# Second attention: the rotary halves of k and q projected from swapped weight columns instead of copied by ScalarE

## The chip, the cores and the metric

The kernel runs on all 8 cores of one Trainium2 chip, two cores to a sequence. Each core has a matrix engine (TensorE, PE in the profile, with PEld for its weight loads), VectorE (DVE), ScalarE (ACT), GpSimd (POOL) and a DMA-issuing engine (SyncE, SP). The metric is the device time in microseconds of the slowest core.

## The reference, cut to what matters

The program is two blocks of attention and feed-forward. The change lies in the second attention (L1), whose q and k are rotated by position before the scores:

```
def _rope(x, theta_base):
    ...
    x1, x2 = (x[..., :d // 2], x[..., d // 2:])
    return jnp.concatenate([x1 * cos - x2 * sin, x2 * cos + x1 * sin], axis=-1)
...
q = (x @ Wq).reshape(b, s, NHQ, HEAD_DIM).transpose(0, 2, 1, 3)    # 32 heads of 16
k = (x @ Wk).reshape(b, s, NHKV, HEAD_DIM).transpose(0, 2, 1, 3)   # 8 heads of 16
q = _rope(q, THETA)
k = _rope(k, THETA)
qg = q.reshape(b, NHKV, q_per_kv, s, HEAD_DIM)
scores = jnp.einsum('bkgqd,bkmd->bkgqm', qg, k) / np.sqrt(HEAD_DIM)
```

Causal mask, softmax, the product with v and the output projection follow. In the kernel the halves of the heads lie in blocks of 32 partitions, so that x2 stands for x1 when block b is exchanged with block b^1. A rotated tile is a * cos + swapped(a) * sin, with the sign in the sine table.

## The kernel before, in words

A core has all 512 tokens for k and v and 256 of its own for q. The block of the second attention starts behind a barrier of all engines at about 362.7 us. In it the order of every engine is written out by hand; engines meet at semaphores only.

**Ahead of the scores.** TensorE projects k (`project(0, 1)`, 12 matmuls of 512 columns: four slices of the 512 inputs, each as high x high, high x low and low x high halves), then q of head group 0 (12 of 256 columns), v (`project_v`, 48 of 128 columns) and q of group 1. ScalarE first splits two units of the coming feed-forward's weights into high halves (`side.act(act, -3, 0)`, L1709, four instructions), VectorE makes the low halves (`side.dve(dve, -4, 0)`, L1713, four instructions). ScalarE then evicts k from its bank (L583), copies the four 32-partition blocks again in exchanged order (`swap`, L592), and does the same for q. VectorE multiplies by cosine (L694), the swapped copy by sine (L696) and adds (L697). ScalarE rounds the sum to the high half (`high_k`, `high_q`, L615, L610), VectorE subtracts for the low half (`low`, L688). GpSimd meanwhile scales two other units of weights (L1700, eight instructions).

**Stacking.** When VectorE has the low halves of k and q, SyncE and ScalarE each issue 6 + 3 DMAs that put the halves into the layout of the scores (`stack`, L507 and L510). TensorE's first scores wait for them.

**The first score stage, s = -1.** Eight steps, each a pair of score matmuls with masks (L835, L821) in one of three pairs of banks. VectorE takes row maxima of each (`maxes`, L672). Between the steps TensorE projects q of groups 2 and 3 (`queries`, 4 matmuls a step), and at step n = 5 it transposes the first maxima (`max_t`, L883). VectorE splits them (`split_max`, L681, L682), and SyncE sends them (`rows`, L523) into the rows of the second kind of scores, `scores_t` (L849), on which ScalarE's exponentials (L646) work. `AT_QUERY` names the steps at which VectorE rotates q of groups 2 and 3 and ScalarE evicts and rounds them: n = 4 and n = 6.

**Stages s = 0 to 4.** Scores of group s + 1 and transposed scores of group s alternate over the three pairs; a pair is refilled when the maxima or the exponential have read it. Then comes the output projection and the last feed-forward.

## Time and profile before

| | |
|---|---|
| runs before | 537.23, 537.25, 560.44 us; median 537.25 |
| the profiled execution | 537.04 us |
| its slowest core (core 4) | span 535.0 us, mean granted TensorE clock 0.911 |
| the other cores | spans 526.8 to 533.5 us |
| busy on core 4 | PE 442.4, DVE 404.9, ACT 281.6, POOL 168.8 us |

The 2.04 us between the span and the execution's time are ahead of the first and behind the last instruction. The cores do not start the second attention together: on core 4 the first projection starts at 362.79 us, on core 6 at 355.33 us. Times below are those of core 4, from the start of its span. A row of a timeline gives when an instruction started, how long it took, and in square brackets how long its engine had been idle before it and who ended that.

### The profile page before, as it was taken

How to read it: one execution, taken by the hardware profiler on the slowest of the kernel's cores; microseconds unless marked ns; L12 is line 12 of the kernel's file. 1: busy time of each engine (PE TensorE's matmuls, PEld its weight loads, DVE VectorE, ACT ScalarE, POOL GpSimd, SP SyncE). 2: the span in 40 equal slices, each digit the busy share in tenths (PEclk: the TensorE clock that was granted, in tenths of full speed). 3: DMA queues.
4: the chain of work that ended last, by engine and by line, in shares of the span. 5: the costliest groups of instructions: out<-in, count | busy, mean ns of one | idle time of the engine just before them, and what ended most of it. 6: DMA issues, size and time to landing. Idle time of an engine off the chain costs nothing. (4 is left out here: it accounts for less than half of the span.)

```text
span 535.0 us, 11222 instructions; the slowest of 8 cores (526.8 to 535.0 us)
## 1 busy us (share of the span) xinstructions
PE 442.4 (83%) x4604; PEld 223.9 (42%) x4604; DVE 404.9 (76%) x709; ACT 281.6 (53%) x361; POOL 168.8 (32%) x197
## 2 busy tenths in 40 slices
PE   3597989879188999999999999786279778489996
PEld 2263333324053444444545444345135444235453
DVE  6779797886788988888988979666586776457555
ACT  3234565634277887779887764326255558021111
POOL 4601335484205321333322828347303122000000
PEclk9999597979688999999999999898776889879999
DMA  8932100022003011211006244204121420000000
GB/s 229 289 96 72 52 2 2 4 13 76 1 2 80 3 41 43 41 41 28 16 2 146 80 146 169 80 0 159 44 90 36 158 82 3 1 1 1 1 20 20
DMA packets 29139, 31.70 MB, mean 59 GB/s; under 512 B 12576, under 2 KB 18336, under 8 KB 29088
## 3 DMA queue, kind: packets, MB, share of 16 engines
q1 hardware_dynamic: 28080, 30.30, 19.7%
q10 hardware_dynamic: 1008, 0.69, 0.5%
q8 instruction: 36, 0.59, 0.5%
q14 instruction: 15, 0.12, 0.1%
HBM read 26.63 MB, written 0.52 MB: 51 GB/s over the span
## 5 line engine op out<-in xcount | busy, mean ns | idle before, releaser
L1171 ACT ACTIVATE mark_home<-nf_vn,nf_offset 128x1536 f16<-128x1536 f32 x70 | 106.9, 1568 | 2.8 <-PEq L513 2.0
L1161 DVE TENSOR_SCALAR mark_home<-nf_vn 128x1536 f16<-128x1536 f32 x95 | 102.8, 1091 | 2.2 <-PE score L1199 2.2
L672 DVE TENSOR_REDUCE a_Mx<-score 128x2 f32<-128x256 f32 (+2 forms) x96 | 79.5, 861 | 22.5 <-PE score L821 22.1
L646 ACT ACTIVATE a_PT<-score 128x1024 f32<-128x1024 f32 (+2 forms) x80 | 64.4, 810 | 58.3 <-PE score L849 37.2
L1194 PE MATMUL score<-mark_home,nf_diag 64*64 64x512 f16 x880 | 79.8, 391 | 15.9 <-DVE nf_dq L1329 11.4
L1199 PE MATMUL score<-mark_home,nf_diag 64*64 64x256 f16 x880 | 62.9, 273 | 0.0
L1194 PEld LDWEIGHTS score<-mark_home,nf_diag 64*64 64x64 f16 x880 | 26.4, 107 | 56.9 <-issue 35.9
L558 POOL TENSOR_SCALAR_AFFINE_SELECT a_PT<-a_PT 128x256 f32<-128x256 f32 x64 | 28.9, 470 | 42.9 <-ACT a_PT L646 42.5
L865 PE MATMUL turn<-a_PT,a_V 128*32 128x128 f32 (+5 forms) x512 | 40.0, 423 | 1.4 <-DVE a_msp L682 1.4
L1283 POOL TENSOR_TENSOR f_hT_lo<-f_xn,f_hT_hi 128x512 f16<-128x512 f32 x11 | 13.5, 1232 | 74.8 <-ACT f_hT_hi L1569 74.8
L1118 POOL TENSOR_TENSOR nf_vn<-row_home,nf_ra 128x1024 f32<-128x1024 f32 x11 | 22.3, 2027 | 35.2 <-DVE nf_ra L1076 18.8
L821 PE MATMUL score<-mask_q,ident_b 64*128 64x128 bf16 (+1 forms) x192 | 30.2, 244 | 0.0
L821 PE MATMUL score<-mask_q,ident_s 64*128 64x128 bf16 (+1 forms) x192 | 29.2, 244 | 0.0
L1824 ACT ACTIVATE f_sg<-score 128x512 f32<-128x512 f32 (+1 forms) x8 | 4.3, 544 | 46.0 <-PE score L1934 46.0
L1474 PE MATMUL turn<-f_xT_hi,f_w_gate 128*128 128x512 f16 x88 | 27.6, 397 | 0.0
L1199 PEld LDWEIGHTS score<-mark_home,nf_diag 64*64 64x64 f16 x880 | 26.6, 108 | 0.1
L849 PE MATMUL score<-mark_home 50*128 50x512 f16 (+3 forms) x128 | 19.6, 344 | 8.1 <-DVE a_Mx L672 4.6
L1474 PE MATMUL turn<-f_xT_hi,f_w_up 128*128 128x512 f16 x88 | 26.3, 380 | 0.0
L835 PE MATMUL score<-mark_home 48*128 48x128 f16 (+3 forms) x128 | 20.7, 337 | 3.1 <-DMA mark_home<-a_qs 1.9
L849 PE MATMUL score<-a_Qst,a_Kst 50*128 50x256 f16 (+3 forms) x128 | 13.7, 263 | 11.2 <-DVE a_Mx L672 4.6
L821 PEld LDWEIGHTS score<-mask_q,ident_s 64*128 64x128 bf16 x192 | 19.7, 107 | 7.4 <-issue 3.1
L1560 ACT ACTIVATE f_w_hi<-turn,nf_qscale 128x512 f16<-128x512 f32 x11 | 9.2, 841 | 24.6 <-PE turn L1456 24.6
(247 smaller groups left out, 1029.5 us busy)
## 6 DMA issues: line engine op xcount, KB each, us to landing
row_home<-in_w SPq DMA_DIRECT2D x22, 256.0 KB, 4.5
mark_home<-in_w SPq DMA_DIRECT2D x3, 1024.0 KB, 6.5
w_home<-in_w SPq DMA_DIRECT2D x4, 704.0 KB, 12.1
w_raw<-in_wqkv SPq DMA_DIRECT2D x4, 512.0 KB, 10.5
xres<-in_w SPq DMA_DIRECT2D x2, 1024.0 KB, 6.2
ao<-in_w SPq DMA_DIRECT2D x2, 1024.0 KB, 7.4
nf_vn<-in_wqkv SPq DMA_DIRECT2D x4, 384.0 KB, 9.1
mark_home<-a_qs SPq DMA_DIRECT2D x21, 64.0 KB, 2.6
```

What stands on the lines that cost most here:

```text
L558: ins = pool.affine_select(out=block, in_=block, compare_op=ALU.is_ge, fill=0.0, base=0, pattern=[[0, 2], [1, QSTEP]], channel_multiplier=-1)
L646: act.activation(PT[hh][:, :, chunk_at[c]:chunk_at[c] + chunk_n[c]], score[pair_of["T", s, hh, c]][:, :, 0:chunk_n[c]], ACT.Exp, scale=sca ...
L672: dve.tensor_reduce(Mx[:, u, :, e, qt], score[pair_of["S", g, hh, t]][:, :, s_at[qt]:s_at[qt] + KEYS * (qt + 1)], AX.X, ALU.max).then_inc( ...
L821: last = pe.matmul(to[:, f, at + lo:at + lo + n], rows[f][64 * f:64 * f + 64, :], tile[64 * f:64 * f + 64, of:of + n], start=False, stop=end)
L849: last = pe.matmul(to[:, f, at:at + N], Kst[g % NKG][rows, kslot_of(g, hh), kt * P:(kt + 1) * P], Qst[g ][rows, hh, kt * QSTEP:TQ], start= ...
L865: last = pe.matmul(to[at:at + 32, QSTEP * kt:TQ], V[:, g % NKG, kt, kv_of(g, f, 2 * u + e), :], PT[2 * u + e][:, f, pt_at[kt]:pt_at[kt] + ...
L1118: e.tensor_tensor(self.blocks(vn[:, 0:2 * D]), self.blocks(self.raw[i % len(self.raw)][:, :]), self.ra12[i % 2][:, :].unsqueeze(2).to_broa ...
L1161: dve.tensor_scalar(over[place % len(over)], unit.vn[i % 2][:, :], NF4_BOUNDS[k], first, ALU.is_le if k < ZERO else ALU.is_gt, ALU.mult).t ...
L1171: act.activation(signs[made % len(signs)], unit.vn[i % 2][:, :], ACT.Sign, scale=SIGN_LINES[n][0], bias=self.offset[:, n:n + 1]).then_inc( ...
L1194: prod = pe.matmul(bank[a][64 * j:64 * j + 64, :], self.diag[half, first + part, :], mask[half, j * D:(j + 1) * D], **ends)
L1199: prod = pe.matmul(bank[2 + a][64 * j:64 * j + 64, 0:D // 2], self.diag[half, first + part, :], mask[half, 2 * D + j * D // 2:2 * D + (j + ...
L1474: last = pe.matmul(to[:, :], w[:, part, k, :], xx[:, k, :], start=(k == 0 and n == 0), stop=(k == DT - 1 and n == 2))
```

## The change

TensorE now makes the swapped halves itself: `project_swapped` repeats a projection with the weight columns in exchanged blocks, as four matmuls of 32 output columns in place of one of 128, each into its own 32 partitions. The products of k and of q of groups 0 and 1 go to three score banks not yet in use, those of groups 2 and 3 to the two alternating banks. VectorE reads both products from the banks and multiplies them by 1/64 and the table in one instruction each (`scalar_tensor_tensor`), then adds as before. ScalarE evicts neither k nor q. The splitting of the two weight units moves on both engines from the head of the block to behind the rounding of q of group 1. In the stage s = -1 the matmuls between the scores are 6, 6, 6, 6, 0, 0, 12, 12 (for a swapped projection, groups of four), the transpose of the first maxima stands ahead of them, and q of group 3 is rotated behind step n = 7. The first attention has `rope is None` and keeps its order.

```diff
-                AT_QUERY = (NCH + 2, SUB - 2)
+                AT_QUERY = (NCH + 2, SUB - 2 if rope is None else SUB - 1)
...
-                uses += [("q", 2), ("q", 3), ("tm", 0, 0)]
+                if rope is None:
+                    uses += [("q", 2), ("q", 3), ("tm", 0, 0)]
+                else:
+                    uses += [("q", 2), ("qw", 2), ("tm", 0, 0), ("q", 3), ("qw", 3)]
...
+                if rope is not None:
+                    x_of.update({("kw", 0): bank[0], ("qw", 0): bank[1], ("qw", 1): bank[2]})
...
+                    if kind in ("q", "qw"):
+                        return (s_qe, g + 1) if rope is None else (s_qrot, 2 * g + (1 if kind == "q" else 2))
                     if kind == "k":
-                        return (s_ke, g + 1) if rope is None else (s_ksw, 4 * (g + 1))
+                        return (s_ke, g + 1) if rope is None else (s_krot, 2 * g + 1)
...
-                        def swap(use, dst, s_out, n):
-
-                            src = x_of[use]
-                            for b in range(4):
-                                act.activation(dst[32 * b:32 * b + 32, :], src[32 * (b ^ 1):32 * (b ^ 1) + 32, 0:n], ACT.Copy,
-                                               scale=1.0 / WS).then_inc(s_out, 1)
...
                         def evac_q(g):
-                            wait(act, s_qd, g - 1)
-                            evac(("q", g), q32[g % 2], s_qp, s_qe, 0, TQ)
-                            if rope is not None:
-                                swap(("q", g), qsw[g % 2], s_qsw, TQ)
+                            if rope is None:
+                                wait(act, s_qd, g - 1)
+                                evac(("q", g), q32[g % 2], s_qp, s_qe, 0, TQ)
 
                         def evac_k(g):
-                            wait(act, s_kd, g)
-                            evac(("k", g), k32, s_kp, s_ke, NG, T)
-                            if rope is not None:
-                                swap(("k", g), ksw, s_ksw, T)
+                            if rope is None:
+                                wait(act, s_kd, g)
+                                evac(("k", g), k32, s_kp, s_ke, NG, T)
...
-                        side.act(act, -3, 0)
...
                         high_q(1)
+                        side.act(act, -3, 0)
...
-                        def rotate(g, s_e, s_sw, s_rot, s_out, a, sw, cos_t, sin_t):
+                        def rotate(kind, g, s_p, s_wp, s_rot, s_out, a, sw, cos_t, sin_t, n):
 
                             link = Chain(dve, s_rot, 2 * g)
-                            dve.wait_ge(s_e, g + 1)
-                            link(dve.tensor_tensor(a[:, :], a[:, :], cos_t[:, :], ALU.mult), False)
-                            dve.wait_ge(s_sw, 4 * (g + 1))
-                            link(dve.tensor_tensor(sw[:, :], sw[:, :], sin_t[:, :], ALU.mult))
+                            dve.wait_ge(s_p, g + 1)
+                            link(dve.scalar_tensor_tensor(out=a[:, :], in0=x_of[kind, g][:, 0:n], scalar=1.0 / WS, in1=cos_t[:, :],
+                                                          op0=ALU.mult, op1=ALU.mult), False)
+                            dve.wait_ge(s_wp, g + 1)
+                            link(dve.scalar_tensor_tensor(out=sw[:, :], in0=x_of[kind + "w", g][:, 0:n], scalar=1.0 / WS, in1=sin_t[:, :],
+                                                          op0=ALU.mult, op1=ALU.mult))
                             dve.tensor_tensor(a[:, :], a[:, :], sw[:, :], ALU.add).then_inc(s_out, 1)
...
                         def rotate_q(g):
                             if rope is not None:
-                                rotate(g, s_qe, s_qsw, s_qrot, s_q32, q32[g % 2], qsw[g % 2], cos_q, sin_q)
+                                wait(dve, s_qd, g - 1)
+                                rotate("q", g, s_qp, s_qwp, s_qrot, s_q32, q32[g % 2], qsw[g % 2], cos_q, sin_q, TQ)
...
-                        side.dve(dve, -4, 0)
+                        if rope is None:
+                            side.dve(dve, -4, 0)
...
                             second_low()
+                            side.dve(dve, -4, 0)
...
+                        def project_swapped(g, part):
+
+                            to = enter(("kw" if part else "qw", g))
+                            n = T if part else TQ
+                            x_hi, x_lo = (xT_hi, xT_lo) if part else (xq_hi, xq_lo)
+                            for k in range(DT):
+                                for i, (w, xx) in enumerate(((wh, x_hi), (wh, x_lo), (wl, x_hi))):
+                                    for b in range(4):
+                                        at = part * D + g * P + 32 * (b ^ 1)
+                                        last = pe.matmul(to[32 * b:32 * b + 32, 0:n], w[:, k, at:at + 32], xx[:, k, :],
+                                                         start=(k == 0 and i == 0), stop=(k == DT - 1 and i == 2))
+                                    if k == DT - 1 and i == 2:
+                                        last.then_inc(s_kwp if part else s_qwp, 1)
                                     yield
...
-                            q = itertools.chain(project(2, 0), project(3, 0))
+                            if rope is None:
+                                q = itertools.chain(project(2, 0), project(3, 0))
+                                steps = [3] * SUB
+                            else:
+                                q = itertools.chain(project(2, 0), project_swapped(2, 0), project(3, 0), project_swapped(3, 0))
+                                steps = [6, 6, 6, 6, 0, 0, 12, 12]
                             for n in range(SUB):
-                                do(q, 3 if NCH == 3 else 4)
-                                if n == AT_BACK:
+                                if n == AT_BACK and rope is not None:
+                                    max_t(0, 0)
+                                do(q, steps[n])
+                                if n == AT_BACK and rope is None:
                                     max_t(0, 0)
                                 yield
...
                             do(project(0, 1))
+                            do(project_swapped(0, 1))
                             do(project(0, 0))
+                            do(project_swapped(0, 0))
                         for i in range(NKG):
                             do(project_v(i))
                         do(project(1, 0))
                         if NKG > 1:
                             do(project(1, 1))
+                        else:
+                            do(project_swapped(1, 0))
+                            pe.wait_ge(s_qrot, 4)
```


ScalarE, head of the block, before (`w_home` and `mark_home` are the weight units, `a_ksw` and `a_qsw` the swapped copies, `a_ks` and `a_qs` the rounded halves, `a_Kst` and `a_Qst` the stacked ones):

```order
L1709 ACTIVATE w_home<-mark_home 128x512 [waits dq_w] x2
L1709 ACTIVATE mark_home<-mark_home 128x1024 [waits dq_lo,dq_w] x2
L583 ACTIVATE a_k<-turn 128x512 [waits a_kp]
L592 ACTIVATE a_ksw<-turn 32x512 x4
L583 ACTIVATE a_q_0<-turn 128x256 [waits a_qp]
L592 ACTIVATE a_qsw<-turn 32x256 x4
L615 ACTIVATE a_ks<-a_k 128x512 [waits a_k32]
L610 ACTIVATE a_qs<-a_q_0 128x256 [waits a_q32]
L507 DMA a_Kst<-a_ks 16x2x512 [waits a_kd,a_init]
L507 DMA a_Kst<-a_ks 16x2x512 x5
L510 DMA a_Qst<-a_qs 16x4x256 [waits a_qd]
L510 DMA a_Qst<-a_qs 16x4x256 x2
```

and now:

```order
L607 ACTIVATE a_ks<-a_k 128x512 [waits a_k32]
L602 ACTIVATE a_qs<-a_q_0 128x256 [waits a_q32]
L511 DMA a_Kst<-a_ks 16x2x512 [waits a_kd,a_init]
L511 DMA a_Kst<-a_ks 16x2x512 x5
L514 DMA a_Qst<-a_qs 16x4x256 [waits a_qd]
L514 DMA a_Qst<-a_qs 16x4x256 x2
L602 ACTIVATE a_qs<-a_q_1 128x256 [waits a_q32]
L1733 ACTIVATE w_home<-mark_home 128x512 [waits dq_w] x2
L1733 ACTIVATE mark_home<-mark_home 128x1024 [waits dq_lo,dq_w] x2
L602 ACTIVATE a_qs<-a_q_0 128x256 [waits a_q32]
L602 ACTIVATE a_qs<-a_q_1 128x256 [waits a_q32]
L638 ACT_TABLE_LOAD
```

Ten of these instructions are gone, and the two rows of weight splitting now stand behind the stacking DMAs and the rounding of q of group 1.

VectorE, head of the block, before:

```order
L1713 SCALAR_TENSOR_TENSOR w_home<-mark_home,w_home 128x512 [waits dq_hi,s_rope]
L1713 SCALAR_TENSOR_TENSOR w_home<-mark_home,w_home 128x512 [waits dq_hi]
L1713 SCALAR_TENSOR_TENSOR mark_home<-mark_home 128x1024 [waits dq_hi] x2
L694 TENSOR_TENSOR a_k<-a_k,ao 128x512 [waits a_ke]
L696 TENSOR_TENSOR a_ksw<-a_ksw,ao 128x512 [waits a_ksw_d]
L697 TENSOR_TENSOR a_k<-a_k,a_ksw 128x512 [waits a_krot]
L694 TENSOR_TENSOR a_q_0<-a_q_0,rope 128x256 [waits a_qe]
L696 TENSOR_TENSOR a_qsw<-a_qsw,rope 128x256 [waits a_qsw_d]
L697 TENSOR_TENSOR a_q_0<-a_q_0,a_qsw 128x256 [waits a_qrot]
L688 TENSOR_TENSOR a_ks<-a_k,a_ks 128x512 [waits a_kb]
L688 TENSOR_TENSOR a_qs<-a_q_0,a_qs 128x256 [waits a_qb]
```

and now, as far as the first maxima:

```order
L691 TENSOR_TENSOR a_q_0<-a_q_0,a_qsw 128x256 [waits a_qrot]
L680 TENSOR_TENSOR a_ks<-a_k,a_ks 128x512 [waits a_kb]
L680 TENSOR_TENSOR a_qs<-a_q_0,a_qs 128x256 [waits a_qb]
L710 TENSOR_SCALAR a_V<-turn 128x32x16 [waits a_vp]
L686 SCALAR_TENSOR_TENSOR a_q_1<-turn,rope 128x256 [waits a_qp]
L689 SCALAR_TENSOR_TENSOR a_qsw<-score,rope 128x256 [waits a_qwp]
L691 TENSOR_TENSOR a_q_1<-a_q_1,a_qsw 128x256 [waits a_qrot]
L680 TENSOR_TENSOR a_qs<-a_q_1,a_qs 128x256 [waits a_qb]
L1737 SCALAR_TENSOR_TENSOR w_home<-mark_home,w_home 128x512 [waits dq_hi] x2
L1737 SCALAR_TENSOR_TENSOR mark_home<-mark_home 128x1024 [waits dq_hi] x2
L664 TENSOR_REDUCE a_Mx<-score 128x2 [waits a_sc] x5
L686 SCALAR_TENSOR_TENSOR a_q_0<-turn,rope 128x256 [waits a_qp,a_qd]
```

The four splitting instructions (here L1737) stand directly ahead of the maxima (L664) now; the rotation opens the block, reading the banks `turn` and `score`.

## Rows read from the trace of the kernel before

**Rows 1.** Windows: busy us (x instructions) per engine, granted clock, DMA share, GB/s.

```profile
386.00:398.00 12.00, 8.95 (x79) 4.38 (x78) 10.33 (x19) 5.25 (x14) 0.85 (x2) 0.78 0.07 18
398.00:410.40 12.40, 11.31 (x156) 6.61 (x152) 7.59 (x13) 6.18 (x8) 4.51 (x5) 0.50 0.39 119
```

**Rows 2.** Timeline of PE: start, duration, instruction, idle before with its releaser.

```profile
362.79 0.38 PE L796 MATMUL turn<-xT_hi,wqkv_hi 128*128 128x512 f16 x1 [1.12 <-PEq L1253]
...
365.38 0.27 PE L796 MATMUL turn<-xq_hi,wqkv_hi 128*128 128x256 f16 x1
...
369.88 0.29 PE L810 MATMUL turn<-wqkv_hi,xT_hi 128*128 128x128 f16 x1 [3.03 <-ACT a_ksw L592]
...
374.11 0.27 PE L796 MATMUL turn<-xq_hi,wqkv_hi 128*128 128x256 f16 x1
...
385.42 0.40 PE L835 MATMUL score<-a_Kst,a_Qst 48*128 48x256 f16 x2 [9.84 <-DMA a_Qst<-a_qs]
```

**Rows 3.** Timeline of ScalarE (ACT), same columns.

```profile
362.77 1.15 ACT L1709 ACTIVATE w_home<-mark_home 128x512 f16<-128x512 f32 x2 [0.46 <-PEq L1253]
364.89 2.00 ACT L1709 ACTIVATE mark_home<-mark_home 128x1024 f16<-128x1024 f32 x2 [0.97 <-DVE w_home L1713]
366.80 0.58 ACT L583 ACTIVATE a_k<-turn 128x512 f32<-128x512 f32 x1
...
377.90 3.79 ACTq L507 DMA_DIRECT2D a_Kst<-a_ks  x6
381.74 1.89 ACTq L510 DMA_DIRECT2D a_Qst<-a_qs  x3
...
397.32 0.42 ACT L610 ACTIVATE a_qs<-a_q 128x256 f16<-128x256 f32 x1 [0.95 <-DVE a_q L697]
397.75 1.28 ACT L646 ACT_TABLE_LOAD   x1
399.05 0.92 ACT L646 ACTIVATE a_PT<-score 128x896 f32<-128x896 f32 x1
```

**Rows 4.** Timeline of VectorE (DVE), same columns.

```profile
358.50 0.68 DVE L300 TENSOR_TENSOR xT_lo<-score,xT_hi 128x512 f16<-128x512 f32 x1
...
365.98 2.36 DVE L1713 SCALAR_TENSOR_TENSOR mark_home<-mark_home 128x1024 f16<-128x1024 f32 x2 [1.18 <-ACT mark_home L1709]
...
371.42 1.41 DVE L697 TENSOR_TENSOR a_k<-a_k,a_ksw 128x512 f32<-128x512 f32 x1
...
375.22 1.15 DVE L697 TENSOR_TENSOR a_q<-a_q,a_qsw 128x256 f32<-128x256 f32 x1
376.29 1.52 DVE L688 TENSOR_TENSOR a_ks<-a_k,a_ks 128x512 f16<-128x512 f32 x1
...
387.39 1.84 DVE L672 TENSOR_REDUCE a_Mx<-score 128x2 f32<-128x512 f32 x2
```

**Rows 5.** Timeline of GpSimd (POOL), same columns.

```profile
357.26 2.22 POOL L1700 TENSOR_TENSOR mark_home<-mark_home,dq_s 128x512 f32<-128x512 f32 x2
...
368.41 5.32 POOL L1700 TENSOR_TENSOR xres<-xres,dq_s 128x512 f32<-128x512 f32 x4 [1.35 <-DMA xres<-in_w]
373.69 5.02 POOL L1700 TENSOR_TENSOR ao<-ao,dq_s 128x512 f32<-128x512 f32 x4
```

**Rows 6.** Timeline of PE: matmuls on parts of the array, two earlier and later stretches.

```profile
130.55 0.28 PE L1199 MATMUL score<-mark_home,nf_diag 64*64 64x256 f16 x4
...
407.61 1.72 PE L865 MATMUL turn<-a_PT,a_V 128*32 128x256 f32 x16
```

**Rows 7.** Groups by line, VectorE, 386 to 398 us: count, busy us, mean ns.

```profile
L672 DVE TENSOR_REDUCE a_Mx<-score 128x2 f32<-128x512 f32 (+1 forms) x8 | 7.5, 952 | 1.1 <-PE score L821 1.1
...
L696 DVE TENSOR_TENSOR a_qsw<-a_qsw,rope 128x256 f32<-128x256 f32 x3 | 1.3, 419 | 1.2 <-ACT a_qsw L592 1.2
```

**Rows 8.** Timeline of PE around the first transposed scores.

```profile
397.81 0.40 PE L849 MATMUL score<-a_Qst,a_Kst 50*128 50x256 f16 x2 [2.15 <-DMA a_Qst<-a_msp]
...
400.02 0.40 PE L835 MATMUL score<-a_Kst,a_Qst 48*128 48x256 f16 x2
```

17 lines of the change are left out of this document (6 added, 11 removed).

## Prediction, made before the changed kernel ran

> **What bounds the kernel now.** The windows came first. From 386 to 398 us, the score stage s = -1, VectorE is busy 10.33 of 12 us, TensorE 8.95, ScalarE 5.25. From 398 to 410.4 us, the stage s = 0, TensorE is busy 11.31 of 12.4 us at a granted clock of 0.50, the 1.2 GHz level [rows 1]. So the change's stage is VectorE's, and the next is TensorE's at the low clock. Then the timelines, engine by engine. TensorE projects k from 362.79 and q from 365.38 us, and has nothing to do for 3.03 us until ScalarE's swapped copy of k frees the bank; ahead of the first scores at 385.42 us it is idle for 9.84 us, until the last stacking DMA lands [rows 2]. ScalarE splits weights until 366.89 us, evicts k at 366.80 only, and issues nine DMAs from 377.90 to 383.63 us [rows 3]. They start when VectorE has the low half of k, 376.29 + 1.52 = 377.81 us [rows 4]. So one chain leads to the first scores: ScalarE's splitting, its evictions and copies, VectorE's rotations, the low half of k, the DMAs. A second chain leads out of the stage: VectorE's maxima from 387.39 us [rows 4], the rotation of q of group 3, its rounding at 397.32, the load of ScalarE's table, the first exponential at 399.05 us [rows 3]. The reader should see that the exponential starts when ScalarE has come to it, not when its scores have: these start at 397.81 us [rows 8]. Behind it TensorE waits: its next scores on that pair of banks start at 400.02 us [rows 8], 0.05 us after the exponential's end at 399.97.
>
> **The head, part by part.** Gone are ScalarE's evictions and copies and the four splittings in front of them. New on TensorE are five swapped projections: one of k (12 groups of four matmuls of 512 columns), four of q (12 groups of 256). What a group costs is the open price. Four matmuls of 64 x 64 tiles and 256 columns took 0.28 us together, from the first one's start to the last one's end [rows 6], as long as one ordinary one of 256 columns, 0.27 us [rows 2]: parts of the array work side by side. In the tiles of 32 columns, float32, 16 matmuls took 1.72 us, 0.108 us each [rows 6], in the stretch of the low clock. The bounds of a group of 256 columns are thus one ordinary matmul's spacing, half of (365.38 - 362.79) / 12 = 0.216 us, so 0.108 us, and four times as much, 0.43 us. I take the lower one, since the first row has q's number of columns and its type. Swapped k then takes 2.6 us, swapped q 1.3.
>
> The Trainium skill (TensorE: Matmul & The Clock Gate, section Wait — 56ns, not 53.3ns?) speaks against that: with hardware decoding off, the sequencer spends about 62 ns on each matmul. By it swapped k would take an estimated 3.0 us and swapped q 3.0, the low half of k would come 2.1 us later than below, and the sum would be about 538.0 us. The four matmuls in 0.28 us [rows 6] do not agree with it.
>
> TensorE: k until 365.4, swapped k 368.0, q 369.3, swapped q 370.6 us. v no longer waits for a copy; its 48 matmuls took 374.11 - 369.88 = 4.23 us with a part at the low clock [rows 2], at most that again, so q of group 1 and its swapped form are done by 377.5.
>
> VectorE: an operation that reads a bank took 0.68 us at 512 columns, the one at 358.50 [rows 4], while GpSimd multiplied, from 357.26 for 2.22 us [rows 5]; with both inputs in SBUF it took 1.41 and 1.52 at 512 and 1.15 at 256 columns [rows 4] while GpSimd worked, until 378.71 us [rows 5], against 0.42 later [rows 7]. The two multiplications read banks now, the sum and the low half do not. So k: first product at 365.7, second 368.2 to 368.9, sum until 370.3. q: products until 370.8 and 371.3, sum 1.15, until 372.4. Low half of k 1.52, until **373.9 us**, against 377.81. ScalarE's rounding of k (0.6 us or less) lies beside the products of q. Upper bound: were the bank-reading operations of q held up too, at 1.15 to 1.26, it would be 375.5; lower bound, nothing held up, 371.9.
>
> The DMAs keep their number. First scores come 385.42 - 377.81 = 7.6 us behind the low half: at **381.5 us, 3.9 us earlier**.
>
> **What takes it back.** ScalarE issues DMAs until 373.9 + 5.8 = 379.7 us, then rounds q of group 1 (0.42) and only then splits the two weight units; VectorE's halves of that work stand directly ahead of its first maxima. The two engines feed each other there: from 362.77 us to 365.98 + 2.36 = 368.34 the eight instructions took 5.57 us [rows 3, 4]. That was beside the projections; now it is on the path. First maxima: 380.2 + 5.6 = **385.8 us, 1.6 us earlier** than 387.39. ScalarE's seven idle microseconds at the block's head hide nothing of it, since the order there puts DMAs first.
>
> In the stage VectorE took 9.9 us from the first maxima to the end of the rotation of q of group 3 (397.29 us), of which 1.1 us idle [rows 7]. The rotation's operations stay 0.42 us each, whether from a bank or not. New ahead of its end are the maxima of step n = 7, 1.2 us (the pair of forms takes 1.84 [rows 4]). TensorE's lead of 4.3 us on the first maxima takes most of the idle time away; I keep 0.3. So 9.9 - 1.1 + 1.2 + 0.3 = 10.3 us, ending at 396.1. Rounding 0.42, table 1.28, small gaps: the first exponential at **397.9 us, 1.15 us earlier**. The whole from low half of k to exponential is 24.0 us now, against 21.2 before.
>
> TensorE in this stage has 24 groups more, 2.6 us at the full clock, about 3.5 with the first part at the low one. Its stage of 10.2 us (from 385.42 to where its last wait begins, 397.81 - 2.15 = 395.66 [rows 2, 8]) becomes 13.7 from 381.5: 395.2 us, just when the rotation of group 3 wants its swapped product. That cover is thin: each microsecond beyond it is one for the exponential. The maxima's rows go out about 2 us earlier, so the first transposed scores and the scores behind them are not late; the pair freed by the exponential is. GpSimd's low halves of groups 2 and 3 and SyncE's stacking of group 1 follow the same times and have several microseconds until they are needed.
>
> **The sum.** 1.15 us reach the exponential; the scores of the group behind it, which hang on the maxima, could come up to 1.7 us earlier. TensorE bounds from there [rows 1], with the same work, so the lead is carried to the end. I take 1.4: 537.04 - 1.4 = **535.6 us** on the profiled execution, which is 0.21 us below the median of the runs; I leave the number as it is. About 2% is what a measurement of this kernel can tell from no change; this is 0.3%.
>
> **The rivals.**
> - *Small matmuls are not small* (slower). Were a group to cost 0.43 us [rows 6], swapped q of group 0 would be ready at 377.1, the low half of k at 379.6, and in the stage 24 groups would add 10.4 us to TensorE: 387.2 + 10.2 + 10.4 = 407.8, exponential near 409.7, 10.7 us later: 547.7 us. It decides from about 0.13 us a group on. Against it: four in 0.28 us. Chance 0.06.
> - *The splitting costs more than the head gives.* The exponential comes 24.0 us behind the low half of k; from 375.05 us on there is no gain. With q's products held up by GpSimd (375.5) and half a microsecond to one of TensorE's lateness in the stage, 537.5 to 538.5, say 538.0 us. For it: GpSimd begins at 368.41 us [rows 5], in the middle of the rotations. The skill's 62 ns lead to the same time. Chance 0.18.
> - *The clock.* The stage s = 0 runs at 0.50 although TensorE is busy [rows 1]; before it TensorE stood still for 2.15 us [rows 8]. If the shorter waits there keep 2.4 GHz, TensorE's 11.3 us shrink, VectorE's 7.6 and the exponentials bound, and about 2.5 us more go: 533.1 us. Against it: the wait behind the exponential stays. Chance 0.12.
> - *Nothing arrives.* Less than 0.4 us of the lead reaches the end, since another core or a later wait decides: 537.0 us. Cores start this block up to 7 us apart, but the slowest one starts last, so the head is on its path. Chance 0.10.
>
> **How the numbers follow.** Forecast 0.54. The range 533.2 to 538.6 takes in forecast, second and fourth rival and the near half of the third: about 0.85, less a little for its edges. Faster by over 2% would be below 526.5, where no case reaches: 0.01. Slower by over 2% is above 548: most of the first rival's case, 0.05. Within: 0.94.
>
> **What would show it.** Right: swapped k in about 2.6 us; products of k and q at 0.7 and 0.4 us beside a busy GpSimd; low half of k near 373.9; first scores near 381.5; four weight splittings of VectorE directly before the first maxima near 385.8; exponential near 397.9 behind its table load. Times of another core are to be taken from its first projection: low half + 11.1, scores + 18.7, maxima + 23.0, exponential + 35.1 us; before these were 15.0, 22.6, 24.6 and 36.3. Wrong: groups spaced well over 0.11 us at the full clock, TensorE instead of VectorE last in the stage, or a clock other than 0.50 in the stage s = 0.

## The result and the profile after

The changed kernel took a median of 537.12 us (534.72 to 540.13, 20 runs), the kernel before on the same chip 540.4 us (536.91 to 582.83, 20 runs): a ratio of 0.996, with a 95% interval of 0.994 to 0.9979. It is faster by 0.4%, some 2.2 us. The kernel before had a median of 537.25 us in its first three runs and of 540.4 us in twenty, so times in us don't compare across the two sets; the ratio does. Ratios here and below leave out slow executions, in which the cores of a die show a lower clock; among these twenty there are five of the kernel before (551 to 583 us) and none of the changed kernel. The head of the page of the kernel after, slowest core (core 2):

```profile
span 536.1 us, 11678 instructions; the slowest of 8 cores (525.2 to 536.1 us)
## 1 busy us (share of the span) xinstructions
PE 452.1 (84%) x4844; PEld 228.7 (43%) x4844; DVE 402.4 (75%) x709; ACT 270.6 (50%) x336; POOL 169.0 (32%) x197
```

On the slowest core of each kernel's profile TensorE works 9.7 us more than before, ScalarE 11.0 us less, VectorE 2.5 us less. The table has the marks of the block, each the mean over the eight cores of one profiled execution, in us from the core's first projection of k. "Next block" is its first transpose.

| | low half of k | first scores | first maxima | first exponential | next block |
|---|---|---|---|---|---|
| before | 15.14 | 22.66 | 24.66 | 36.39 | 104.45 |
| predicted (core 4's before: 15.0, 22.6, 24.6, 36.3) | 11.1 | 18.7 | 23.0 | 35.1 | |
| after | 12.69 | 20.54 | 24.45 | 35.98 | 102.99 |
| after, cores 0, 1, 5 | 11.4 | 19.1 | 23.0 | 34.5 | 101.0 |
| after, the other five | 13.5 | 21.4 | 25.4 | 36.9 | 104.2 |

The eight cores fall into two kinds, and the three of one kind come within 0.6 us of the forecast at every mark. What divides them shows in TensorE's timeline at the head of the block. First core 0, then core 2:

```profile
358.65 0.38 PE L793 MATMUL turn<-xT_hi,wqkv_hi 128*128 128x512 f16 x1 [1.12 <-PEq L1277]
358.86 0.38 PE L793 MATMUL turn<-xT_lo,wqkv_hi 128*128 128x512 f16 x1
```

```profile
365.62 0.58 PE L793 MATMUL turn<-xT_hi,wqkv_hi 128*128 128x512 f16 x1 [1.12 <-PEq L1277]
366.00 0.63 PE L793 MATMUL turn<-xT_lo,wqkv_hi 128*128 128x512 f16 x1
...
370.26 0.63 PE L793 MATMUL turn<-xT_hi,wqkv_lo 128*128 128x512 f16 x1
370.82 0.40 PE L808 MATMUL score<-xT_hi,wqkv_hi 128*32 128x512 f16 x4
371.06 0.38 PE L808 MATMUL score<-xT_lo,wqkv_hi 128*32 128x512 f16 x4
...
374.95 0.29 PE L808 MATMUL score<-xq_hi,wqkv_hi 128*32 128x256 f16 x4
375.06 0.28 PE L808 MATMUL score<-xq_lo,wqkv_hi 128*32 128x256 f16 x4
```

On core 2 the twelve matmuls of k stand 0.43 us apart, at 1.2 GHz (granted clock 0.50), on core 0 0.216 us, at 2.4 GHz (1.00). The k of core 2 takes 5.2 us instead of 2.6. Its swapped form is at the full clock again: each group of four matmuls of 512 columns takes 0.216 us, each of 256 columns 0.11 us. VectorE on core 2, from the first product:

```profile
371.00 0.69 DVE L686 SCALAR_TENSOR_TENSOR a_k<-turn,ao 128x512 f32<-128x512 f32 x1 [7.52 <-PE turn L793]
373.66 0.69 DVE L689 SCALAR_TENSOR_TENSOR a_ksw<-score,ao 128x512 f32<-128x512 f32 x1 [1.97 <-PE score L808]
374.38 1.10 DVE L691 TENSOR_TENSOR a_k<-a_k,a_ksw 128x512 f32<-128x512 f32 x1
...
377.59 1.52 DVE L680 TENSOR_TENSOR a_ks<-a_k,a_ks 128x512 f16<-128x512 f32 x1
...
386.09 1.29 DVE L1737 SCALAR_TENSOR_TENSOR w_home<-mark_home,w_home 128x512 f16<-128x512 f32 x2
388.57 2.36 DVE L1737 SCALAR_TENSOR_TENSOR mark_home<-mark_home 128x1024 f16<-128x1024 f32 x2 [1.19 <-ACT mark_home L1733]
390.85 4.14 DVE L664 TENSOR_REDUCE a_Mx<-score 128x2 f32<-128x512 f32 x5
```

It waits for TensorE where it waited for ScalarE before. The splitting now stands straight before the maxima, whose first five follow without a gap; before they began at 387.39 us of core 4 behind their scores [rows 4]. Now the end of the stage, ScalarE and then TensorE on the same core:

```profile
400.63 0.42 ACT L602 ACTIVATE a_qs<-a_q 128x256 f16<-128x256 f32 x1 [4.07 <-DVE a_q L691]
401.06 1.28 ACT L638 ACT_TABLE_LOAD   x1
402.36 0.92 ACT L638 ACTIVATE a_PT<-score 128x896 f32<-128x896 f32 x1
```

```profile
395.37 0.27 PE L895 MATMUL turn<-ident,a_Mx 128*8 128x128 f32 x1 [0.81 <-DVE a_q L686]
...
400.00 0.28 PE L861 MATMUL score<-a_Qst,a_Kst 50*128 50x256 f16 x2 [0.26 <-DMA a_Qst<-a_msp]
...
403.33 0.28 PE L847 MATMUL score<-a_Kst,a_Qst 48*128 48x256 f16 x2 [1.70 <-ACT a_PT L638]
```

The chain is the one foretold: rotation of q of group 3, its rounding, the table, the exponential. But TensorE came to the transposed scores after a wait of 0.26 us instead of 2.15 [rows 8]. Windows of both stages, the twelve us before the exponential's chain and 12.4 us around it, which answer to [rows 1]:

```profile
388.60:400.60 12.00, 10.93 (x179) 6.51 (x177) 11.90 (x19) 1.30 (x2) 0.67 (x1) 0.89 0.10 18
400.60:413.00 12.40, 10.21 (x166) 5.79 (x165) 8.22 (x12) 7.49 (x11) 4.71 (x5) 0.72 0.37 114
```

VectorE is busy 11.90 of 12 us in s = -1. In s = 0 TensorE is busy 10.21 instead of 11.31 us, at a granted clock of 0.72 instead of 0.50: it spends more of the stage at 2.4 GHz. (Core 4, the one of [rows 1], has 0.72 as well.) Over the eight cores the 12.4 us behind the first exponential ran at 0.52 before and 0.70 after, and from the exponential to the next block it took 68.06 us before, 67.01 after. So of the 1.46 us by which the next block starts earlier, 0.41 were there at the exponential and 1.05 came behind it. They go together with the clock of this stage: the ninth exponential starts 11.2 to 12.0 us behind the first on the seven cores at 0.72, 13.6 us on core 6, which has 0.59, and 13.0 to 13.2 us on all eight cores of the kernel before, at 0.50 to 0.54. Behind this stage the cores differ again: two of the seven, cores 3 and 4, need 67.9 and 68.8 us to the next block. From the next block on the means are 66.84 and 67.39 us. Single cores take either about 66.3 or about 67.8 us there, in both kernels, so in one execution each this difference says nothing.

### The profile page after: what moved, and what is told of

It is laid out like the page before. It is cut to its first block and busy times, and to the rows that moved or that the text cites. A ratio compares the mean times of both kernels' runs of the same rounds, so it can differ in the third digit from the quotient of the medians.

```text
span 536.1 us, 11678 instructions; the slowest of 8 cores (525.2 to 536.1 us)
## 1 busy us (share of the span) xinstructions
PE 452.1 (84%) x4844; PEld 228.7 (43%) x4844; DVE 402.4 (75%) x709; ACT 270.6 (50%) x336; POOL 169.0 (32%) x197
## 5 line engine op out<-in xcount | busy, mean ns | idle before, releaser
L664 DVE TENSOR_REDUCE a_Mx<-score 128x2 f32<-128x256 f32 (+2 forms) x96 | 79.2, 861 | 21.4 <-PE score L833 21.1
L1218 PE MATMUL score<-mark_home,nf_diag 64*64 64x512 f16 x880 | 79.9, 391 | 15.9 <-DVE nf_dq L1353 11.4
L1307 POOL TENSOR_TENSOR f_hT_lo<-f_xn,f_hT_hi 128x512 f16<-128x512 f32 x11 | 13.1, 1194 | 75.3 <-ACT f_hT_hi L1593 75.3
L1724 POOL TENSOR_TENSOR mark_home<-mark_home,dq_s 128x512 f32<-128x512 f32 x14 | 19.9, 1449 | 10.7 <-DMA mark_home<-in_w 10.7
L1584 ACT ACTIVATE f_w_hi<-turn,nf_qscale 128x512 f16<-128x512 f32 x11 | 9.3, 842 | 24.6 <-PE turn L1480 24.6
## 6 DMA issues: line engine op xcount, KB each, us to landing
w_home<-in_w SPq DMA_DIRECT2D x4, 704.0 KB, 12.8
```

Source lines behind the costliest of these rows:

```text
L664: dve.tensor_reduce(Mx[:, u, :, e, qt], score[pair_of["S", g, hh, t]][:, :, s_at[qt]:s_at[qt] + KEYS * (qt + 1)], AX.X, ALU.max).then_inc( ...
L1218: prod = pe.matmul(bank[a][64 * j:64 * j + 64, :], self.diag[half, first + part, :], mask[half, j * D:(j + 1) * D], **ends)
```

## The experiments

All ratios are to the kernel before on the same chip, with their 95% interval. Marks are means over eight cores of one profiled execution, as above. The runs stand in three groups of four, each group on a chip of its own: splitting at the head, both warm heads and the move; the two with q of group 2 early, table and GpSimd; and the four of the pieces together. Marks have no such reference to the kernel before, so a small difference of marks between groups counts for less than one within a group. The ratios of the warm head, of the move alone and of the first and the last of the pieces together rest on three executions each.

### The splitting at the head again

The changed kernel, with the four weight splittings where they had been:

```diff
+                        side.act(act, -3, 0)
                         if NKG > 1:
                             evac_q(0)
...
                         high_q(1)
-                        side.act(act, -3, 0)
```

and likewise `side.dve(dve, -4, 0)` ahead of `rotate_k(0)`.

> The changed kernel with the splitting of the two weight units put back at the head of the block on ScalarE and VectorE; all else as changed. Theory (the swapped projection shortens the chain to the low half of k, and the splitting behind the stacking gives part of it back): VectorE's rotation starts up to 2.7 us later where the projection of k ran at 2.4 GHz and hardly later where it ran at 1.2 GHz, since the splitting (5.6 us) lies beside the projections; the low half of k comes 0 to 1.5 us later than with the change, but the first maxima follow the first scores by about 1 us instead of 3.9, and the first exponential is then set by TensorE's stage. Counted from each core's first projection: low half +12.7 to +13.7, first maxima +21.5 to +22.5 (change 24.5 on average), first exponential +34 to +35.5 (change 36.0). Ratio to the kernel before 0.992 to 0.996. Rival (the place of the splitting does not matter, or its old place holds up the rotation more than its new place the maxima): first exponential at +36.5 or later, ratio 0.997 to 1.002.

Ratio 0.9964 (0.9938 to 0.9991), the change's own. The first scores come at +20.47, the first maxima at +21.20, 3.3 us earlier than in the change, and the first exponential at +36.02 us, where it was (36.05 without cores 0 and 1, whose granted clock was 0.89 over the whole execution). The theory had it at +34 to +35.5, the rival at +36.5 or later: neither was right. The swapped projections without the move thus have the whole gain of the change. VectorE on core 7 from the first maxima, then all engines in that stretch:

```profile
378.33 0.69 DVE L664 TENSOR_REDUCE a_Mx<-score 128x2 f32<-128x512 f32 x1 [1.70 <-PE score L831]
380.60 1.23 DVE L664 TENSOR_REDUCE a_Mx<-score 128x2 f32<-128x1024 f32 x1 [1.57 <-PE score L831]
382.63 0.69 DVE L664 TENSOR_REDUCE a_Mx<-score 128x2 f32<-128x512 f32 x1 [0.81 <-PE score L831]
383.97 1.84 DVE L664 TENSOR_REDUCE a_Mx<-score 128x2 f32<-128x1024 f32 x2 [0.64 <-PE score L831]
```

```profile
377.60:385.00 7.40, 7.40 (x92) 4.01 (x94) 3.64 (x4) 0.00 (x0) 0.00 (x0) 0.65 0.11 29
```

TensorE is busy all 7.40 us, at 0.65, and VectorE half of them: it waits for scores, since the projections of q of group 2 and their swapped form stand between them. So the stage may have two chains of about equal length: VectorE's splitting with its maxima, and TensorE's scores with 24 matmuls and 24 swapped groups between them, in part at the low clock. To take away the one gives nothing. The next two runs try this.

### q of group 2 ahead of the first scores

Into TensorE's wait for the stacking DMAs, once in the change as it is, once with the splitting at the head:

```diff
+                            do(project(2, 0))
+                            do(project_swapped(2, 0))
                             pe.wait_ge(s_qrot, 4)
...
-                                steps = [6, 6, 6, 6, 0, 0, 12, 12]
+                                steps = [0, 0, 0, 0, 0, 0, 12, 12]
```

> The changed kernel with both projections of q of group 2 made before the first scores, where TensorE waits 5 us for the stacking DMAs, instead of between the scores of the first stage; the splitting stays ahead of the first maxima. Putting the splitting first (first maxima 3.3 us earlier) left the first exponential 15.5 us behind the first scores, as with the change (15.4). Theory now: two chains of about equal length bound the first stage, TensorE's (scores with 24 groups between them, at the low clock for the first four steps) and VectorE's (splitting, then maxima and rotations back to back). Removing TensorE's alone moves the first exponential by 0.5 us or less: it stays 15.0 to 15.4 us behind the first scores. Rival (TensorE's work alone bounds the stage): 13.5 us or less. Time: 0 to 0.5 us below the change, ratio 0.993 to 0.996.

Ratio 0.9995 (0.997 to 1.002), where 0.993 to 0.996 was expected. The theory had the direction wrong: it expected 15.0 to 15.4 us from first scores to first exponential, and it took 17.2, against 15.4 in the change. TensorE on core 1 shows how:

```profile
383.91 0.31 PE L847 MATMUL score<-a_Kst,a_Qst 48*128 48x256 f16 x2 [1.19 <-DMA a_Qst<-a_qs]
...
388.53 0.61 PE L847 MATMUL score<-a_Kst,a_Qst 48*128 48x512 f16 x2 [3.33 <-DVE a_Mx L664]
...
392.32 0.37 PE L895 MATMUL turn<-ident,a_Mx 128*8 128x128 f32 x1 [1.13 <-DVE a_q L686]
```

With nothing to project between the scores it stands still for 3.33 us, until VectorE, still splitting, has taken the first maxima. Behind that the scores of 512 columns take 0.61 us, at 1.2 GHz; in the change they take 0.61 us at first and 0.39 from 5.5 us behind the first scores on (core 2). The granted clock from first scores to first exponential was 0.70 on the mean, against 0.87 in the change. The chip is not the reason: the two runs below on the same chip, whose stages keep these projections, had 0.85 and 0.86. So the work that filled those waits went with a higher clock.

> Both: the splitting at the head of the block and both projections of q of group 2 before the first scores. Theory (two equal chains): only now the stage gets shorter. First maxima 0.8 us behind the first scores, then VectorE's 10.2 us of work to the end of the rotation of group 3, rounding and table load 1.75: first exponential 12.7 to 13.5 us behind the first scores instead of 15.5, and 33 to 33.8 us behind the first projection on average; ratio 0.989 to 0.993. Rival (something else sets the stage's length, such as the rows' DMAs or q of group 3): 14.5 us or more, ratio 0.994 or more.

Ratio 0.9919 (0.989 to 0.9949), exponential at +33.87 us, 13.29 behind the first scores. With both chains cut the exponential comes 2.1 us before the change's; the one cut alone gave nothing, the other alone lost 2.2. The mean is where two equal chains put it, 12.7 to 13.5 us. By core it is 12.0 us on the two that kept a granted clock of 0.96 to 1.00 in the stage, and 12.4 to 14.6 us on the six at 0.65 to 0.87, while VectorE is busy 11.4 to 11.6 us on all eight. VectorE's work is thus the lower bound now, and the clock adds to it.

### The clock at the head

Ten matmuls of 512 columns, whose results nobody reads, in the waits of the block before:

```diff
+                        keep(7)
                         next_input(QT - 1)
+                        keep(3)
```

> The changed kernel with ten extra matmuls of 512 columns in the tail of the first feed-forward, 7 while TensorE waits for the last normalised tile and 3 behind its last product; their product is read by nobody. Theory: with ScalarE's splitting gone from the head, the projection of k is on the path, and the clock at which it runs counts: in the profile of the change the low half of k comes 11.3 to 11.6 us behind the first projection on the three cores at 2.4 GHz and 12.9 to 13.8 us on the five at 1.2 GHz. If the extra matmuls keep the high clock, all cores come to +11.3 to +11.6 and the first exponential to +34.4 to +34.7; ratio to the kernel before 0.991 to 0.994. Rival (the clock at the head is covered by later waits, or the extra matmuls do not keep it): ratio as the change, 0.995 to 0.997.

Ratio 0.9913 (0.9872 to 0.9953). All eight cores project k at 2.4 GHz; the low half comes at +11.30 to +11.55, the exponential at +34.84 on the mean. What the five slow cores of the change lack is thus the clock of their first matmuls. The ratio's interval overlaps that of the change; the marks show the gain, 1.1 us at the exponential and 1.5 us at the next block (101.45 instead of 102.99).

> The kernel before with the same ten extra matmuls. Theory: there ScalarE splits weights for 4 us beside the projection of k, so the head's clock is nearly covered: low half of k moves by 0.5 us at most on cores whose head ran at 1.2 GHz (15.2 to 15.9 us against 14.5 to 15.0), ratio 0.998 to 1.0. Rival (the high clock at the head helps either kernel alike): ratio 0.995 to 0.997.

The same edit in the kernel before: 0.9981 (0.9953 to 1.0008), low half at +14.64 against 15.14, exponential at +35.89 against 36.39. There ScalarE's splitting covers most of it: the first eviction started when it was through, 4.0 us behind the first projection [rows 2, 3], where k is done after 2.6 us at the full clock and after 5.2 at the half. In the kernel before the four cores with a slow head had the low half at 15.5, the others at 14.8, 0.65 us apart; in the change it is 2.0. The ratio was forecast right (0.998 to 1.0), and with its interval reaching over 1 it shows no clear gain.

### Only the move of the splitting

The kernel before, with nothing but the move:

```diff
-                        side.act(act, -3, 0)
...
                         high_q(1)
+                        side.act(act, -3, 0)
```

and VectorE's part likewise.

> The kernel before with only the splitting moved as in the change (behind the rounding of q of group 1 on ScalarE, ahead of the first maxima on VectorE); ScalarE still evicts and copies. Theory: low half of k up to 1.9 us earlier (+13.1 instead of 15.0 where the head is at 2.4 GHz, no earlier at 1.2 GHz), but the first maxima come 11.9 us behind it instead of 9.6, and the first exponential 0.4 us later or more, so the move alone loses: ratio 1.0 to 1.004. Rival (the gain of the change comes from the move, not from the swapped projections): ratio 0.996 to 0.998.

Ratio 1.0077 (1.0044 to 1.0109), slower, and by more than was expected (1.0 to 1.004). The low half of k comes at +13.1 us on the cores whose head is at 2.4 GHz, but the first maxima 14.5 us behind it (expected 11.9). ScalarE on core 2:

```profile
380.85 3.79 ACTq L507 DMA_DIRECT2D a_Kst<-a_ks  x6
384.68 1.89 ACTq L510 DMA_DIRECT2D a_Qst<-a_qs  x3
386.62 0.38 ACT L583 ACTIVATE a_q<-turn 128x256 f32<-128x256 f32 x1 [6.86 <-issue]
387.03 1.17 ACT L592 ACTIVATE a_qsw<-turn 32x256 f32<-32x256 f32 x3
```

The eviction of q of group 1, its copies and VectorE's rotation now stand between the DMAs and the splitting: VectorE's first half of a split starts 3.9 us behind the last DMA's issue (390.52 us on this core), in the change 1.0 (386.09 behind 385.08). The move alone costs 3.1 us at the exponential. In the change it costs nothing there and gives nothing; the gain is that of the swapped projections.

### The table early

A one-column exponential before the stage, so that the table is loaded by then:

```diff
                         side.act(act, -3, 0)
+                        if rope is not None:
+                            act.activation(early[:, :], mhalf[:, :], ACT.Exp)
```

> The changed kernel with an exponential of one column on ScalarE behind the splitting, so that its table is loaded in ScalarE's idle time ahead of the rounding of q of group 2. Theory: the first exponential hangs on the rounding of group 3 and the table's 1.28 us; it comes 1.2 us earlier, 14.2 us behind the first scores, and TensorE's wait of 1.70 us behind it shrinks to 0.5. The lead reaches the end: ratio 0.992 to 0.995. Rival (the scores themselves or the maxima of the next group are next in line at once): under 0.4 us of it arrive, ratio as the change.

Ratio 0.9975 (0.995 to 1.0), not the 0.992 to 0.995 of the theory. ScalarE, then TensorE on core 2:

```profile
388.01 1.28 ACT L632 ACT_TABLE_LOAD   x1
...
399.14 0.42 ACT L603 ACTIVATE a_qs<-a_q 128x256 f16<-128x256 f32 x1 [4.07 <-DVE a_q L694]
399.46 1.28 ACT L641 ACTIVATE a_PT<-score 128x896 f32<-128x896 f32 x2
```

```profile
400.41 0.28 PE L850 MATMUL score<-a_Kst,a_Qst 48*128 48x256 f16 x2 [0.27 <-ACT a_PT L641]
...
404.79 0.28 PE L864 MATMUL score<-a_Qst,a_Kst 50*128 50x256 f16 x2 [1.83 <-DMA a_Qst<-a_msp]
```

The exponential stands 14.05 us behind the first scores instead of 15.44, as expected, and nothing of it is left at the next block: TensorE waits 0.27 us instead of 1.70 for the exponential, and then 1.83 us for the DMA with the row of the next maxima. From exponential to next block 68.8 us, against 67.0.

### GpSimd's products behind its rounding

`side.pool(pool, -2)` behind `low(3)` instead of before `low(2)`, so that GpSimd is idle during the rotations.

> The changed kernel with GpSimd's scaling of two weight units (eight multiplications, 9.2 us) moved behind its low halves of q of groups 2 and 3. Theory: VectorE's sums and low halves, which read two SBUF operands, are held up by it (low half of k 1.52 us against 0.68, sums 1.10 and 0.72 against 0.68 and 0.42); without it the low half of k comes 1.4 to 1.8 us earlier (9.6 to 10.0 us behind the first projection at the high clock), while the operations that read a bank stay at 0.69 and 0.42. First exponential 1.4 to 1.8 us earlier, ratio 0.992 to 0.994. Rival (these operations take this long in any case, or the scaling is missed later): low half of k within 0.5 us of the change's, or waits of ScalarE for the scaled units in the stage s = 1.

Ratio 0.9951 (0.993 to 0.9972), where 0.992 to 0.994 was expected. VectorE, then ScalarE on core 0:

```profile
370.99 0.69 DVE L694 TENSOR_TENSOR a_k<-a_k,a_ksw 128x512 f32<-128x512 f32 x1
...
373.91 0.69 DVE L683 TENSOR_TENSOR a_ks<-a_k,a_ks 128x512 f16<-128x512 f32 x1
```

```profile
374.68 4.79 ACTq L511 DMA_DIRECT2D a_Kst<-a_ks  x6
379.51 1.95 ACTq L514 DMA_DIRECT2D a_Qst<-a_qs  x3
```

The low half of k takes 0.69 instead of 1.52 us and comes 1.6 us earlier on the cores with a fast head (+9.84). But the six stacking DMAs take 4.79 us to issue instead of 3.82 on core 0, the first scores stand 8.56 us behind the low half instead of 7.85, and little is left at the exponential: 0.2 us on the mean, and about 0.5 us if cores of the same kind are compared, since six heads were slow here and five in the change. What makes the issue slower is open: in the stretch of those DMAs the core's DMA engines are busy 0.25 of the time, 0.23 in the change, so traffic hardly differs.

### The pieces together

Warm head, q of group 2 early, splitting at the head:

> The splitting at the head, both projections of q of group 2 before the first scores, and the ten extra matmuls in the tail of the first feed-forward. The parts measured alone: first exponential 2.1 us earlier than with the change for the first two (33.9 us behind the first projection on average), 1.1 us for the third. Theory: they add, since the first two shorten the stage and the third the head; where the head runs at the high clock the exponential came at +31.2 to +32.1 on three of four cores in the run without the extra matmuls. Expected +31.5 to +32.5 on average, ratio 0.987 to 0.991. Rival (with the splitting at the head again the head's clock is covered, as in the kernel before): +33.3 or later, ratio 0.991 or more.

Ratio 0.9871 (0.9802 to 0.9939), exponential at +32.51 us. The ratio meets the theory and the exponential comes at its upper end (+31.5 to +32.5): the pieces add.

The same, with one unit's splitting in VectorE's gap before the low half of q of group 1, and GpSimd late:

> As the previous one, with two more moves: VectorE's low half of the second split unit behind the rotation of q of group 1 (where it waited 2.7 us for ScalarE), and GpSimd's scaling behind its low halves of groups 2 and 3. GpSimd's move alone made the low half of k 1.2 us earlier on average, but the first scores only 0.5, since the stacking DMAs then took 4.8 + 2.0 us to issue instead of 3.9 + 1.9, beside the load of the next weights. Theory: low half of k at +9.6 to +10.2, first scores at +17.8 to +18.6, first exponential at +30.8 to +31.8, ratio 0.985 to 0.990. Rival (the second unit's low half now delays the low half of q of group 1, or the late scaling is missed in the stage s = 1): no better than the previous one.

Ratio 0.9867 (0.9819 to 0.9915), exponential at +31.52 us, both as expected.

The first of these two with eight idle matmuls before the first scores:

> The first of these with eight more matmuls of 512 columns, read by nobody, behind the projections that now stand before the first scores, so that TensorE idles about 1 to 2 us less there. It tests the clock in the first stage: without them its first four steps ran at 0.50 on most cores. Theory (less idle time keeps the high clock): the first stage at 0.8 to 1.0, first exponential 12.0 to 12.8 us behind the first scores instead of 13.3. Rival (it falls all the same, or VectorE bounds the stage, so the clock does not count there): 13.0 to 13.5 us.

Ratio 0.9863 (0.9826 to 0.9901). The first stage ran at 0.88 instead of 0.72, and the exponential stood 13.25 us behind the scores, 13.69 without the fillers. By the mean this is the rival's number (13.0 to 13.5), as if the clock did not count. By core it does. Cores 3 and 5 kept 1.00 and took 12.0 us, four cores at 0.87 took 13.1 to 13.3, and cores 2 and 4, at 0.77 and 0.76, took 14.5. The stage on core 3 and on core 2, and VectorE on core 2:

```profile
377.00:389.10 12.10, 8.59 (x146) 5.38 (x146) 11.39 (x18) 2.13 (x4) 1.34 (x2) 1.00 0.21 56
```

```profile
378.90:393.50 14.60, 11.27 (x146) 6.57 (x146) 11.59 (x19) 2.11 (x3) 1.34 (x2) 0.77 0.35 93
```

```profile
388.58 1.23 DVE L664 TENSOR_REDUCE a_Mx<-score 128x2 f32<-128x1024 f32 x1 [1.63 <-PE score L831]
...
390.87 0.42 DVE L689 SCALAR_TENSOR_TENSOR a_qsw<-turn,rope 128x256 f32<-128x256 f32 x1 [0.73 <-PE turn L806]
```

On core 3 VectorE is busy 11.39 of 12.10 us: it bounds the stage. On core 2 its work is the same, and it waits for scores and for the swapped product of group 3, which TensorE makes at 1.2 GHz there. So once q of group 2 is out of the stage, VectorE sets 12.0 us, and up to 2.5 us more are the clock's. The fillers helped where the clock stayed up to the stage's end, and the theory's 12.0 to 12.8 us are reached on these two cores only.

The second of them with the table early:

> The second of these with ScalarE's table loaded early. Alone that made the first exponential 1.4 us earlier behind the first scores (14.1 for 15.4 us), but the next block started 68.8 us behind it instead of 67.0, so nothing arrived. Theory (the exponential's start is not next in line for the end: the maxima and TensorE are): the ratio is that of the second one within 0.002. Rival (what was lost there was chance of the clock in stage s = 0): 0.002 or more below it.

Ratio **0.9842 (0.9794 to 0.9889)**, exponential at +30.40 us, 1.1 earlier than without it. This time it is not lost: the next block comes at +97.46 instead of +98.42 us, against the theory, by which the lead would not arrive. On core 7 TensorE's wait for the row of maxima behind the exponential is 1.33 us here, and it was 1.83 (core 2) where only the table was early; what the rest hangs on is open. The last four kernels ran six times each, and their intervals overlap, so the times don't rank them; only the marks of one execution each do. Each of the four has its whole interval below the change's, and the last has the lowest ratio of all, 0.9842.

## Why the prediction was right and wrong

The time moved the way it was forecast and by nearly as much: 0.4% against 0.26%, inside the interval. That is luck in part, and two things were wrong.

**What counts as no change** was wrong. I wrote that about 2% is what a measurement of this kernel can tell from no change. Twenty runs of each tell 0.2%: the interval ends at 0.9979, so the kernel is faster, and clearly. The 0.94 for a change within 2% holds, but it says nothing on the question that the forecast of 1.4 us raised. If a gain of 0.3% is believed, it has to be asked first how finely it will be measured.

**The size came out by errors that cancel.** The step that failed is the head, k until 365.4 and the low half at +11.1: it measured +12.69, 1.6 us later, since five of eight cores project k at 1.2 GHz. Against it stand 0.7 us that the way from there to the exponential was shorter than forecast, and the 1.05 us behind the exponential, where the forecast had 0.25. So 0.41 + 1.05 us stand at the next block, for 1.15 + 0.25 forecast. By the prediction's own steps:

- *A swapped group of 256 columns takes 0.108 us*: right, 0.11 us, and 0.216 us for 512. Swapped k took 2.6, swapped q 1.3 us. With the 62 ns a matmul that the Trainium skill (TensorE: Matmul & The Clock Gate, section Wait — 56ns, not 53.3ns?) states for hardware decoding off, a group would take an estimated 0.25 us; these rows have 0.027 us per matmul. The Trainium skill (TensorE: Matmul & The Clock Gate, section Why this matters for your kernels) has three matmuls of 32 output columns run 2.38 times as fast as one after another. This case goes further: four cost what one of 128 columns costs.
- *Products that read a bank are not held up by GpSimd, sums and low halves are*: right, 0.69 and 0.42 us against 1.10 and 1.52; the run with GpSimd late has all of them at 0.69 and 0.42. The Trainium skill (SBUF — State Buffer, Who interferes with whom) says so of VectorE's instructions with two inputs in SBUF, and the trace agrees.
- *k until 365.4, low half at +11.1*: the term that was mis-sized, 12.69 on the mean. Core 4 had a head at 2.4 GHz, and I took its k, 2.6 us, for every core's. In the kernel before cores 0, 1, 5 and 6 already had 0.58 to 0.63 us a matmul at the head; ScalarE's splitting hid three quarters of it (0.65 us were left of 2.6). The change took that cover away: k at 1.2 GHz takes 2.6 us more on five of eight cores, and their low half comes 2.0 us later than on the other three. The experiment with the warm head gives it back.
- *First scores 7.6 us behind the low half*: 7.85. *First maxima 11.9 behind the low half*: 11.8. *Exponential 24.0 behind it*: 23.3.
- *What takes it back is the splitting in front of the maxima*: half of the cause, though the time fits. Without it the exponential is where it was. The stage's 24 groups more on TensorE, which the prediction put just level with VectorE, were the other half: the two had to be cut together to gain 2.1 us, and "that cover is thin" was the truer sentence.
- *1.15 us reach the exponential*: 0.41 on the mean. Cores with a fast head go from 36.0 (four cores) to 34.5 (three), 1.5 us; cores with a slow one from 36.75 to 36.9.
- *The stage s = 0 runs at 0.50 as before*: wrong, 0.70 on the mean. The third rival, with a chance of 0.12, came true in part: 1.05 us of its 2.5. It made up for the head.
- *The first rival's sum* counts 0.43 us also for the groups of 512 columns, where four times 0.216 is 0.86; its swapped q of group 0 would be ready at 382.3 us and not at 377.1. As no group cost that, nothing hangs on it.

Of the other rivals, the small matmuls that are not small did not occur. That the splitting costs more than the head gives fits the five slow cores at the exponential, where they gain nothing, but with another cause. That the lead does not arrive is seen only with the early table.

What stays open: why the 12.4 us behind the exponential keep a higher clock in the change. It goes together with the shorter wait there, 0.26 instead of 2.15 us on the cores shown, and with more work in the stage ahead; in the kernel before with only the warm head it stayed at 0.52, in the one with only the move it was 0.59. In that last one the five cores whose wait was 1.7 to 1.8 us had 0.62 or 0.63, the three with 2.1 or 2.2 us had 0.52 to 0.59. No run separates the wait from the work. Nor was the new spacing of the projections in the stage, or the later rotation of group 3, tried by itself. Open as well is how a head comes to be at one clock or the other: the five that were slow in the change are not the four that were slow before.

## What to carry to other kernels

Before work is taken off the front of a chain, look on every core, not only on the slowest, at what it covered; here it covered a projection at half the clock. If an engine's step has been moved and the end stands still, look for a second chain of the same length before judging the step, and cut both in one run: apart, the two cuts moved the way from the first scores to the first exponential by 0.1 and by 1.8 us the wrong way, together by 2.1 us the right way. And read such a run by core before the mean: the mean of the fillers said that the clock did not count, the cores said that it did. Matmuls with 32 output columns each, four side by side, are a cheap way to permute partitions where TensorE has time to spare, and they move 11 us off ScalarE. Look also at the clock of the stages behind: here 0.41 us of the lead were there at the exponential, and 1.05 us came behind it, at 0.70 instead of 0.52.

## What was not expected of the hardware

The granted clock stood at a third value, neither of the two levels, in the records of all cores of the four runs on the second chip, for 30 to 45 us of the span on cores 0 to 3 and 5 to 18 us on the others. Elsewhere it stood so only on cores 0 and 1 of the run with the splitting at the head, for some 130 us. Core 0 of the run with q of group 2 early:

```profile
380.00:382.00 2.00, 2.00 (x47) 1.54 (x48) 0.10 (x1) 0.39 (x2) 0.00 (x0) 0.81 0.36 105
...
384.00:386.00 2.00, 0.84 (x14) 0.45 (x8) 0.94 (x1) 1.97 (x2) 0.00 (x0) 0.81 0.21 56
```

It is 0.81 while TensorE is busy without a pause and still 0.81 where it is mostly idle. The matmuls follow it: 0.31 us for 256 columns on core 1 of that run, against 0.28 at the full clock. The Trainium skill (TensorE: Matmul & The Clock Gate, section Seeing it yourself) names a peak-current limiter that takes a whole die to 13/16 of the clock; that is 0.81, and the number agrees. Its cost was not measured apart.
